# Another order of a pair's attention work, and other loads at the edges of three stages

## Chip, core and metric

One NeuronCore of a Trainium2 chip runs one program with three stages. The time is device microseconds of one execution. TensorE (PE) has one queue for matmuls and one for its weight loads, VectorE is DVE, ScalarE is ACT, GpSimd is POOL, and SyncE (SP) issues most of the DMAs.

## What is computed

For 64 images a patch embedding gives 196 tokens of 192 numbers. Then comes a retention layer and then a mixture of 8 experts with a capacity:

```python
h = tokens(x)                                  # 98 pairs of patches, weights of their own
q, k = xpos(n @ Wq, 1), xpos(n @ Wk, -1)       # n = layernorm(h); 6 heads of 128
s = (q @ k.T) * DQK ** -0.5 * decay_mask       # 196 x 196 for each head and image
o = groupnorm(s @ (n @ Wv))                    # 6 heads of 64, statistics over head and tokens
h = h + (o * silu(n @ Wg)) @ Wo
h = h + experts(layernorm(h))                  # routed by argmax, sorted, capacity, gelu
```

Everything is float32.

## The kernel before

`tokenize` walks over 98 steps in a ring of 7 slots of the buffer `patches`. A step's load holds pixels and weights (768 KB). ACT and DVE mix the channels of a step (`scale_first_channel`, `merge_channels`), PE multiplies (`product`), ACT copies the result out (`copy_h`), DVE counts statistics (`count`, which runs two steps behind the mixing) and normalizes, PE transposes into `xT`, and SP stores the rows to DRAM. `product` starts from a bias row (`brow`) that was worked out on DVE, written to DRAM by a POOL DMA (`bias_kept`) and is read back by SP (`load_bias`).

`attend` goes over 32 pairs of images. Its order is written out by hand: `pair(r, par)` exists once for each engine, and each engine runs the listed helpers strictly in that order, with semaphore waits inside them. Work of four pairs overlaps: in the pass of pair p also run the rest of p-1 (`gated`), the output product and residual of p-2 (`added`), and the routing of p-3 (`routed`).

The steps that the change moves are these. `project(p, n)`, n from 0 to 5, makes a query unit (n even) or a key unit (n odd) of head pair n // 2 in one of two accumulators, `pj[0]` and `pj[1]`. It has a wide part (128 rows, L770) and a narrow part (two times 64 rows, L778), and a flag says which comes first. ACT swaps halves into SBUF (`swap`, L964), POOL multiplies by the sine (`turn`, L1051), DVE multiplies by the cosine out of PSUM (`straighten`, L1133), and POOL adds the two (`rotate`, L1059). `scores(p, hp, i)` (L840, 64-row parts) needs both rotated units of its head pair, and there is one `s_bank`. `decay` (DVE, L1143) empties it, `outputs` (L854) multiplies with the values, `copy_outputs` (ACT, L972) empties that.

The group normalization of p-1 runs through DVE: `output_statistics`, `aggregate`, a small product on PE (`group_statistics`), `read_group_statistics`, `rsqrt_seed` and three `rsqrt_step`, `scale_groupnorm` (three small operations on tiles of 6 columns, L1205 to L1207, each waiting for the one before). ACT then runs `normalize_outputs` twice (L1005), and DVE `gate_outputs` (L1213), for which `project_out` (PE, L874) of the next pass waits. `shift_logits`, `choose_experts`, `weigh_tokens`, `read_prefix` and `place_tokens` route p-3 on DVE, and POOL then scatters its rows (`dispatch`, four indirect DMAs, L1066). Before DVE may overwrite such rows, `add_residual` waits until the dispatch of an earlier pair has landed:

```python
dve.wait_ge(rows_out, tail * 64 - 64)
```

At the end of `attend`, SP and ACT write nine empty tiles to DRAM (`mark_empty`), SP loads the first group's weights and tables, and then its rows. `experts` runs groups of tokens through two products. Each stage is one `Block`, and at its end all engines meet. POOL runs a DRAIN there.

Of the kernel before, what the change touches and what calls it, by code (L numbers as in the profile page):

```python
# [37 lines left out]
PARTS = 3  # L38
ROUNDS = HALF // RING
# [140 lines left out]
def tokenize(nc, a, h_dram, bias_dram, xT):  # L180

    with ExitStack() as ctx:
# [5 lines left out]

        PIXELS, WEIGHTS = 2 * C * KC * B, 2 * KC * D
        patches = sb("patches", [128, RING, PIXELS + WEIGHTS])  # L190
# [38 lines left out]
        block = ctx.enter_context(nc.Block())  # L229

        @block.sync
        def _(sp):
# [366 lines left out]
def attend(nc, a, h_dram, z_dram, xT, prob, count, groups, plan, first):  # L599
    with ExitStack() as ctx:  # L600
# [3 lines left out]
        def sem(name):  # L604
            return ctx.enter_context(nc.semaphore(name))

        UNITS = 2 * NP
        wqk = sb("wqk", [128, UNITS, 3, 128])
        wv = sb("wv", [128, 3, H * DV + E])
        wg = sb("wg", [128, 2, 3, 128])  # L610
        wo = sb("wo", [128, NP, E + D])
        gnw = sb("gnw", [128, NP])
        gnb = sb("gnb", [128, NP])
        sw = sb("sw", [DC, ND, E])
        swb = sb("swb", [128, 4, E])
        cos_t = sb("cos_t", [128, 2, N])
        sin_t = sb("sin_t", [128, 2, 2, N])
        mask = sb("mask", [128, H, WIDE])
        block64 = sb("block64", [128, 128])
        earlier = sb("earlier", [128, 128])  # L620
        earlier_b = sb("earlier_b", [128, 128], BF16)
        ones = sb("ones2", [128, 128], BF16)
        tid = sb("tid", [128, NT])
        expert, pick = sb("expert", [128, 4, E]), sb("pick", [128, 4, E])
# [8 lines left out]
        gate = sb("gate", [128, 2, NP, 2, N])  # L633
        gst = sb("gst", [128, NP, 2, 6])
# [6 lines left out]
        lst = sb("lst", [128, 4, 6])  # L641
        z = sb("logits", [128, 4, E])
        zmax = sb("zmax", [128, 4])
        ez = sb("ez", [128, 4, E])
        rank = sb("rank", [128, 4, E])
# [14 lines left out]
        QK_SLOT, G_SLOT = (0, 1, 0, 1, 1, 0), (0, 1)  # L660

        qk_weights_in, weights_in = sem("qk_weights_in"), sem("weights_in")
# [21 lines left out]
        block = ctx.enter_context(nc.Block())  # L684
        qk_loads = [(wqk, "Wqk"), (cos_t, "c_cos"), (sin_t, "c_sin")]
        loads = [(wv[:, :, 0:H * DV], "Wv"), (mask, "c_mask"), (wg, "Wg"), (wo[:, :, E:], "Wo"), (gnw, "gn_w"),
                 (gnb, "gn_b"), (sw, "sw"), (swb, "sb"), (block64, "c_block"), (earlier, "c_before"), (tid, "c_tid"),
                 (expert, "c_expert"), (pick, "c_pick"), (count, "c_region"), (centre, "c_centre"), (woT, "Wo_T")]
        QK_IN, ALL_IN = 16 * len(qk_loads), 16 * len(loads)
# [18 lines left out]
        def _(sp):  # L708
# [22 lines left out]
            for t, name in qk_loads:  # L731
                load_flat(t, name, qk_weights_in)
# [25 lines left out]
            first.load_tables(sp, a)  # L758
# [5 lines left out]
        def _(pe):  # L764
# [21 lines left out]
            def project(p, par, n, wide_first):  # L786
# [5 lines left out]
                elif n == 1:  # L792
                    if later(p):
                        pe.wait_ge(g_gated, p * 2)
                elif n < 4:
                    pe.wait_ge(qk_straight, p * 6 + (n - 1))
                elif n == 4:
                    pe.wait_ge(v_copied, p * 2 + 2)
                else:
                    pe.wait_ge(g_gated, p * 2 + 1)  # L800
# [5 lines left out]
            def values(p, par, i, wide_first):  # L806

                bank = pj[i]
# [1104 lines left out]
```

## Time and profile before

| | |
|---|---|
| three runs | 1930.35, 1932.57, 1932.86 us; median 1932.57 |
| profiled execution | 1931.93 us, its span 1930.0 us |
| PE busy | 1798.4 us (93%) |
| DVE busy | 1407.0 us (73%) |
| POOL busy | 1005.0 us (52%) |
| ACT busy | 739.0 us (38%) |

Tokens take from 0 to 241 us, attention to about 1450 us, the experts the rest. In the attention, PE is busy nearly all the time and the mean spacing of two pairs is constant over most of it, so that a fraction of a microsecond in a pair counts some thirty times, while an edge between two stages counts once.

### The profile page before, as it was taken

To read this page: it belongs to the slowest core of one execution; us is meant where nothing else is said; L and a number is where in the kernel's file an instruction comes from. 1 tells how busy PE (TensorE), PEld (TensorE's weight loads), DVE (VectorE), ACT (ScalarE), POOL (GpSimd) and SP (SyncE) were. 2 spreads that over 40 slices of the span, in tenths; PEclk is the share of its full clock that TensorE was granted. 3 is DMA by queue.
4 is the path that set the end of the run, shared out by engine and by line. 5 is a ranking of instruction groups with operands and counts; after the bars stand their busy time and mean duration, and the time that the engine had idled before them with its cause. 6 is when DMAs were issued, how large, how long until landed. Compare 5 with 4: busy or idle time off the path is not lost.

```text
span 1930.0 us, 35904 instructions
## 1 busy us (share of the span) xinstructions
PE 1798.4 (93%) x12250; PEld 1249.4 (65%) x12250; DVE 1407.0 (73%) x4210; ACT 739.0 (38%) x1800; POOL 1005.0 (52%) x702
## 2 busy tenths in 40 slices
PE   6878779999999999999999999999938999999998
PEld 3444446666666666666666666666627888888887
DVE  6888825777778778778777778777765777576664
ACT  4666613332333333333333333333313443444444
POOL 0000047677777777777776777777731222254442
PEclk9777779999999999999999999999978999999999
DMA  8999740000000000000000000000026565578765
GB/s 342 411 392 392 287 130 22 24 31 28 28 31 28 29 31 28 29 31 29 28 31 28 28 31 28 29 31 28 25 58 231 182 198 180 181 235 249 222 211 183
DMA packets 134836, 228.64 MB, mean 118 GB/s; under 512 B 35472, under 2 KB 103065, under 8 KB 134528
## 3 DMA queue, kind: packets, MB, share of 16 engines
q1 hardware_dynamic: 118704, 204.48, 31.2%
q0 software_dynamic: 14592, 20.88, 3.3%
q8 instruction: 98, 1.61, 0.3%
q10 hardware_dynamic: 1360, 1.00, 0.2%
q14 instruction: 82, 0.67, 0.1%
HBM read 181.11 MB, written 36.59 MB: 113 GB/s over the span
## 4 chain that ended last, share of the span: by engine, by line
PE 72%; DVE 9%; issue 2%; SPq 1%; DMA 1%; POOL 1%; ACT 0%; ACTq 0%; DVEq 0%; POOLq 0%
PE pj L770 19%; PE pj L778 10%; PE ffn_o L1712 10%; PE s_bank L840 8%; PE m_bank L874 7%; PE ffn_h L1695 7%; PE o_bank L854 5%; PE ffn_h L1699 4%; DVE att_rot L1133 3%; DVE prob L1261 2%; DVE att_lst L1231 2%; PE ffn_x L1683 1%; DVE att_row L1234 1%; POOL att_rot L1059 0%; DMA att_sin_t<-in_c_sin 0%
## 5 line engine op out<-in xcount | busy, mean ns | idle before, releaser
L1051 POOL TENSOR_TENSOR att_swapped<-att_swapped,att_sin_t 128x784 f32<-128x784 f32 x192 | 355.0, 1849 | 411.0 <-ACT att_swapped L964 410.2
L1059 POOL TENSOR_TENSOR att_rot<-att_rot,att_swapped 128x784 f32<-128x784 f32 x192 | 355.6, 1853 | 66.0 <-DVE att_rot L1133 60.5
L770 PE MATMUL pj<-att_x,att_wqk 128*128 128x392 f32 x768 | 299.5, 513 | 10.3 <-DMA att_sin_t<-in_c_sin 10.3
L964 ACT ACTIVATE att_swapped<-pj 128x784 f32<-128x784 f32 x192 | 158.0, 823 | 374.9 <-PE pj L778 293.4
L840 PEld LDWEIGHTS s_bank<-att_rot 64*128 64x128 f32 (+1 forms) x3072 | 211.6, 162 | 60.2 <-issue 9.5
L1808 POOL DMA_INDIRECT out<-ffn_y,ffn_token x105 | 106.1, 1010 | 256.2 <-DVE ffn_y L1558 240.0
L1782 ACT ACTIVATE xT<-ffn_h,xT 128x256 f32<-128x256 f32 (+1 forms) x342 | 130.7, 459 | 260.5 <-PE ffn_h L1699 259.4
L1143 DVE TENSOR_TENSOR att_sm<-s_bank,att_mask 128x528 f32<-128x528 f32 x192 | 135.7, 707 | 119.8 <-PE s_bank L840 112.9
L840 PE MATMUL s_bank<-att_rot 64*128 64x196 f32 (+1 forms) x3072 | 211.3, 276 | 5.4 <-POOL att_rot L1059 5.4
L1712 PE MATMUL ffn_o<-xT 128*128 128x192 f32 x1260 | 215.5, 327 | 0.1
L1133 DVE TENSOR_TENSOR att_rot<-pj,att_cos_t 128x784 f32<-128x784 f32 x192 | 186.0, 969 | 39.2 <-ACT att_swapped L964 37.8
L770 PEld LDWEIGHTS pj<-att_x,att_wqk 128*128 128x128 f32 x768 | 135.5, 190 | 115.7 <-issue 37.6
L1712 PEld LDWEIGHTS ffn_o<-xT 128*128 128x128 f32 x1260 | 203.4, 190 | 0.3 <-issue 0.3
L1066 POOL DMA_INDIRECT dispatched<-att_row,att_slot_i x128 | 135.2, 1057 | 108.0 <-DVE att_slot_i L1276 75.9
L778 PE MATMUL pj<-att_x,att_wqk 64*128 64x392 f32 x768 | 176.0, 535 | 0.0
L874 PE MATMUL m_bank<-att_wo,att_cc 128*128 128x200 f32 (+1 forms) x768 | 145.7, 340 | 11.2 <-DVE att_cc L1213 10.3
L426 PE MATMUL tok<-tok_patches,tok_mix 128*64 128x192 f32 x784 | 120.3, 445 | 37.9 <-DVE tok_mix L372 37.2
L1695 PE MATMUL ffn_h<-xT 128*128 128x256 f32 (+1 forms) x684 | 149.8, 369 | 1.1 <-ACT xT L1773 0.8
L874 PEld LDWEIGHTS m_bank<-att_wo,att_cc 128*128 128x128 f32 (+1 forms) x768 | 118.7, 167 | 32.0 <-DVE att_cc L1213 10.6
L1695 PEld LDWEIGHTS ffn_h<-xT 128*128 128x128 f32 x684 | 121.4, 192 | 15.5 <-issue 1.1
L372 DVE SCALAR_TENSOR_TENSOR tok_mix<-tok_patches,tok_mwb,tok_mix 128x128 f32<-128x128 f32 x392 | 120.0, 348 | 8.5 <-ACT tok_mix L301 3.5
L972 ACT ACTIVATE att_cc<-o_bank 128x392 f32<-128x392 f32 x96 | 47.2, 491 | 179.1 <-PE o_bank L854 179.1
(192 smaller groups left out, 2729.9 us busy)
## 6 DMA issues: line engine op xcount, KB each, us to landing
tok_patches<-in_patches SPq DMA_DIRECT2D x98, 768.0 KB, 7.3
xT<-in_w SPq DMA_DIRECT2D x114, 576.0 KB
att_x<-xT SPq DMA_DIRECT2D x32, 392.0 KB, 2.8
h_rows<-tok_hs SPq DMA_DIRECT2D x98, 96.5 KB, 6.7
xT<-dispatched SPq DMA_DIRECT2D x48, 196.0 KB, 2.5
att_hres<-h_rows SPq DMA_DIRECT2D x32, 193.0 KB
xT<-in_b SPq DMA_DIRECT2D x57, 96.0 KB
ffn_fix_rows<-dispatched SPq DMA_DIRECT2D x24, 196.0 KB, 2.6
```

Source lines behind the costliest of these rows:

```text
L770: ins = pe.matmul(out(side), lhs(side, slice(0, 128), 1 - side, side), rhs(side, slice(0, 128), 1 - side, side), start=first, stop=not first)
L778: ins = pe.matmul(out(side), lhs(side, at, side, 2), rhs(side, at, side, 2), start=first, stop=not first)
L840: ins = pe.matmul(s_bank[0:keys.stop - keys.start, j, t * N:t * N + N - keys.start], k[:, keys], q[:, keys.start:N], start=(part == 0), st ...
L874: ins = pe.matmul(m_bank[0:rows.stop - rows.start, t * (E + D):(t + 1) * (E + D)], cc[:, par, m, i, rows], wo[:, m], start=(m == 0), stop= ...
L964: act.activation(swapped[:, n % 2].rearrange("p t i n -> p t (i n)"), pj[QK_SLOT[n]][:, ::-1, 0:2 * N], ACT.Copy).then_inc(qk_swapped, 1)
L1051: pool.tensor_tensor(swapped[:, n % 2], swapped[:, n % 2], sin_t[:, n % 2].unsqueeze(2).broadcast_to([128, 2, 2, N]), ALU.mult).then_inc(q ...
L1059: pool.tensor_tensor(dst, dst, swapped[:, n % 2], ALU.add).then_inc(qk_rotated, 1)
L1066: pool.indirect_dma_start(z_dram, bass.IndirectOffsetOnAxis(ap=slot_i[0:n, par, t:t + 1], axis=0), row[0:n, par, t, E:], None).then_inc(ro ...
L1133: dve.tensor_tensor(rot[:, head_slot(par, n // 2), n % 2], pj[QK_SLOT[n]][:, :, 0:2 * N].rearrange("p t (i n) -> p t i n", i=2), cos_t[:, ...
L1143: dve.tensor_tensor(sm[:, i], s_bank[:, :, 0:WIDE], mask[:, 2 * hp:2 * hp + 2], ALU.mult).then_inc(s_decayed, 1)
L1695: pe.matmul(h_out(m)[:, 0:n], w1[:, s, m * 128:(m + 1) * 128], xfT[:, s, 1 - m % 2, 0:n], start=(m < 4), stop=False, skip_group_check=True)
L1712: ins = pe.matmul(o_bank[(i * S + s) % 2][:, t * D:(t + 1) * D], hid[:, s, m, t * 128:(t + 1) * 128], w2[:, s, m], start=(m == 0), stop=(m ...
```

## The change

At the edges: `tokenize` issues all seven first loads before it waits for the bias. The attention's large weights no longer have buffers of their own. They live in the ring `patches`, and `AttentionWeights.load_after` issues their loads in the tokens' last round, when the slots below them are done with. Twelve small loads stay in `attend`. The experts' tables are loaded ahead of `mark_empty`. The three blocks end without POOL's drain.

In a pair: the values take `pj[0]` and the gates `pj[1]`. PE makes query and key units 0 to 3, then values 0, unit 4, values 1, gates 0, unit 5, gates 1. Scores of a pair stand after a narrow part, and where possible before one. On DVE the routing's first steps come first, the rsqrt steps are spread out, and `scale_groupnorm` comes after the last `straighten`. On ACT both `normalize_outputs` come after the second `half_tanh`. On POOL `dispatch` goes from after the fourth rotation to the pair's end.

```diff
-        block = ctx.enter_context(nc.Block())
+        block = ctx.enter_context(nc.Block(no_gpsimd_drain=True))     # in all three stages
...
             load(0, 0)
...
-            load(1, 1)
-            load(2, 2)
-            load(3, 3)
+            for s in range(1, RING):
+                load(s, s)
             sp.wait_ge(bias_kept, 16)
             for s in range(RING):
                 load_bias(s, s)
-                if s >= 4:
-                    load(s, s)
...
             for s in range(RING):
                 store_rooted(ROUNDS - 1, s)
+                early.load_after(sp, a, s)
...
+    def load_after(self, sp, a, s):
+        if s == 1:
+            self.load(sp, a, "Wqk", self.wqk, self.qk_in)
+            self.load(sp, a, "c_cos", self.cos_t, self.qk_in)
+        elif s == 2:
+            self.load(sp, a, "c_sin", self.sin_t, self.qk_in)
+            self.load(sp, a, "Wo", self.wo[:, :, E:], self.others_in)
+        elif s == 3:
+            self.load(sp, a, "Wv", self.wv[:, :, 0:H * DV], self.others_in)
+        elif s == 4:
+            self.load(sp, a, "c_mask", self.mask, self.others_in)
+        elif s == 5:
+            self.load(sp, a, "Wg", self.wg, self.others_in)
...
-        QK_SLOT, G_SLOT = (0, 1, 0, 1, 1, 0), (0, 1)
+        QK_SLOT, V_SLOT, G_SLOT = (0, 1, 0, 1, 1, 0), (0, 0), (1, 1)
...
             load_x(0, 0)
-            for t, name in qk_loads:
-                load_flat(t, name, qk_weights_in)
             load_x(1, 1)
...
+            sp.wait_ge(ends_ready, 1)
+            first.load_tables(sp, a)
             mark_empty(sp, range(0, E // 2))
             sp.wait_ge(pairs_planned, 1)
             first.load_weights(sp, a, groups, 0)
-            first.load_tables(sp, a)
```

PE's order of a pair (the lists of p, p-1, p-2 and p-3 joined, conditions left out):

```diff
 project 0, scores(p-1, 2, 0), project 1, project_out(p-2, 0)
-scores(p-1, 2, 1), project 2, outputs(p-1, 2), project_out(p-2, 1), project 3
-scores(p, 0, 0), values 0, prefix(p-3), group_statistics(p-1), values 1
-scores(p, 0, 1), gates 0, project 4, scores(p, 1, 0), outputs(p, 0)
-project 5, scores(p, 1, 1), gates 1, outputs(p, 1)
+project 2, scores(p-1, 2, 1), project 3, project_out(p-2, 1), values 0
+scores(p, 0, 0), outputs(p-1, 2), project 4, scores(p, 0, 1), values 1
+group_statistics(p-1), prefix(p-3), gates 0, scores(p, 1, 0), outputs(p, 0)
+project 5, scores(p, 1, 1), gates 1, outputs(p, 1)
```

The other engines, in the same manner:

```diff
 ACT
-swap 0, swap 1, copy_outputs(p-1, 2), swap 2, exponentiate, swap 3, copy_values 0, copy_values 1
-half_tanh 0, swap 4, swap 5, copy_outputs 0, normalize(p-1, 0), half_tanh 1, normalize(p-1, 1)
+swap 0 to 3, copy_outputs(p-1, 2), exponentiate, copy_values 0, swap 4, copy_values 1
+half_tanh 0, copy_outputs 0, swap 5, half_tanh 1, normalize(p-1, 0), normalize(p-1, 1)
 copy_outputs 1
 POOL
-turn 0, scale_logits, turn 1, rotate 0, rotate 1, turn 2, rotate 2, turn 3, rotate 3
-dispatch(p-3), turn 4, rotate 4, turn 5, rotate 5
+turn 0, scale_logits, rotate 0, turn 1, rotate 1, turn 2, turn 3, rotate 2, rotate 3
+turn 4, rotate 4, turn 5, rotate 5, dispatch(p-3)
 DVE, the end of a pair
-..., rsqrt_seed, three rsqrt_step, gates 0, scale_groupnorm, straighten 4, decay(1, 0)
-scale_rows, decay(1, 1), straighten 5, gates 1, gate_outputs(p-1), output_statistics(p, 0)
+..., decay(1, 0), read_prefix, two rsqrt_step, decay(1, 1), straighten 5, scale_groupnorm
+gates 1, output_statistics(p, 0), place_tokens(p-3), scale_rows, gate_outputs(p-1)
 DVE, the start of the next
-decay(p-1, 2, 0), shift_logits(p-3), straighten 0, add_residual(p-2, 0), ...
+shift_logits(p-3), choose_experts(p-3), straighten 0, decay(p-1, 2, 0), straighten 1
+add_residual(p-2, 0), decay(p-1, 2, 1), straighten 2, ...
```

## Rows read from the trace of the kernel before

**Rows 1.** Busy time by stretch: start and end, length, engines with counts, granted clock, DMA

```profile
50.00:100.00 50.00, 41.08 (x239) 21.19 (x239) 44.80 (x176) 33.31 (x132) 0.00 (x0) 0.73 1.03 409
...
350.00:1300.00 950.00, 938.07 (x6798) 609.66 (x6794) 728.51 (x1916) 315.56 (x584) 701.30 (x450) 1.00 0.09 29
```

**Rows 2.** Timeline of PE, a pair: start, length, operation, count, [idle before <- releaser]

```profile
821.97 1.58 PE L770 MATMUL pj<-att_x,att_wqk 128*128 128x392 f32 x4
823.48 0.93 PE L778 MATMUL pj<-att_x,att_wqk 64*128 64x392 f32 x4
...
836.03 1.48 PE L770 MATMUL pj<-att_x,att_wqk 128*128 128x392 f32 x4
837.44 0.93 PE L778 MATMUL pj<-att_x,att_wqk 64*128 64x392 f32 x4
838.20 1.07 PE L840 MATMUL s_bank<-att_rot 64*128 64x196 f32 x16
839.11 0.87 PE L778 MATMUL pj<-att_wv,att_x 64*128 64x392 f32 x4
...
842.43 1.58 PE L770 MATMUL pj<-att_wv,att_x 128*128 128x392 f32 x4 [0.38 <-DVE att_rot L1133]
...
854.35 1.07 PE L840 MATMUL s_bank<-att_rot 64*128 64x196 f32 x16
855.35 0.93 PE L770 MATMUL pj<-att_x,att_wg 128*128 128x196 f32 x4
...
857.80 1.58 PE L770 MATMUL pj<-att_x,att_wqk 128*128 128x392 f32 x4
```

**Rows 3.** Timeline of ACT, late in the same pair

```profile
854.56 0.82 ACT L964 ACTIVATE att_swapped<-pj 128x784 f32<-128x784 f32 x1 [3.52 <-PE pj L778]
```

**Rows 4.** Timeline of POOL in the same pair

```profile
825.36 1.84 POOL L1051 TENSOR_TENSOR att_swapped<-att_swapped,att_sin_t 128x784 f32<-128x784 f32 x1 [1.94 <-ACT att_swapped L964]
...
846.07 1.01 POOL L1066 DMA_INDIRECT dispatched<-att_row,att_slot_i  x1 [1.71 <-DVE att_slot_i L1276]
...
851.24 1.86 POOL L1051 TENSOR_TENSOR att_swapped<-att_swapped,att_sin_t 128x784 f32<-128x784 f32 x1
...
855.46 1.86 POOL L1051 TENSOR_TENSOR att_swapped<-att_swapped,att_sin_t 128x784 f32<-128x784 f32 x1 [0.44 <-ACT att_swapped L964]
857.40 1.85 POOL L1059 TENSOR_TENSOR att_rot<-att_rot,att_swapped 128x784 f32<-128x784 f32 x1
```

**Rows 5.** Timeline of DVE in the same pair and at the last pairs

```profile
825.99 1.26 DVE L1240 TENSOR_TENSOR att_logits<-att_row,att_ny 128x32 f32<-128x32 f32 x1
827.29 0.19 DVE L1241 TENSOR_TENSOR att_logits<-att_logits,att_swb 128x32 f32<-128x32 f32 x1
...
1402.56 0.18 DVE L1240 TENSOR_TENSOR att_logits<-att_row,att_ny 128x32 f32<-128x32 f32 x1
...
1419.50 1.38 DVE L1213 SCALAR_TENSOR_TENSOR att_cc<-att_cc,att_gate 128x1176 f32<-128x1176 f32 x1 [2.75 <-ACT att_cc L1005]
```

**Rows 6.** Timeline of PE at the start, at the edge and at the last pairs

```profile
15.49 0.32 PE L422 MATMUL tok<-tok_brow,tok_halves_b 6*128 6x192 bf16 x1 [15.49 <-DMA tok_brow<-bias_rows]
...
250.24 2.98 PE L770 MATMUL pj<-att_x,att_wqk 128*128 128x392 f32 x4 [10.27 <-DMA att_sin_t<-in_c_sin]
...
1420.94 4.10 PE L874 MATMUL m_bank<-att_wo,att_cc 128*128 128x200 f32 x12 [10.28 <-DVE att_cc L1213]
```

**Rows 7.** DMA issues: queue, count, KB each, median us from issue to landing

```profile
dispatched<-att_row,att_slot_i POOLq DMA_INDIRECT x128, 2.9
...
att_gnw<-in_gn_w SPq DMA_DIRECT2D x1, 1.5 KB, 9.5
```

**Rows 8.** Timeline of DVE, first count and first instructions of the attention stage

```profile
17.69 0.36 DVE L383 BATCH_NORM_STATS2 tok_st<-tok_hs 128x6 f32<-128x192 f32 x1 [2.81 <-ACT tok_hs L310]
...
244.59 0.17 DVE L1115 MEMSET att_ones<- 128x128 bf16 x1
```

**Rows 9.** The end of the last stage: duration ns min/median/max, first and last start

```profile
L1376 POOLq DRAIN  x1: 4379/4379/4379, 1925.4 to 1925.4; - x1
```

More of the change, by code:

```diff
@@ L596, in load_tables, with attend @@
         sp.dma_start(self.tid[:, 0], a["c_tid"]).then_inc(self.tables_in, 16)
-def attend(nc, a, h_dram, z_dram, xT, prob, count, groups, plan, first):
+def attend(nc, a, h_dram, z_dram, xT, prob, count, groups, plan, first, early):
     with ExitStack() as ctx:
@@ L682, in attend @@
         chain_sem, alone = sem("att_chain"), sem("att_alone")
[L684 to L689, printed above, removed]
+        block = ctx.enter_context(nc.Block(no_gpsimd_drain=True))
+        loads = [(gnw, "gn_w"), (gnb, "gn_b"), (sw, "sw"), (swb, "sb"), (block64, "c_block"), (earlier, "c_before"),
+                 (tid, "c_tid"), (expert, "c_expert"), (pick, "c_pick"), (count, "c_region"), (centre, "c_centre"),
+                 (woT, "Wo_T")]
+        QK_IN, ALL_IN = 16 * 3, 16 * (4 + len(loads))
         def live(q):
@@ L916, in pair @@
                     project_out(p - 2, par, 0)
+                if now:
+                    project(p, par, 2, True)
                 if gated:
@@ L919, in pair @@
                 if now:
-                    project(p, par, 2, False)
-                if gated:
-                    outputs(p - 1, 2)
+                    project(p, par, 3, False)
                 if added:
@@ L925, in pair @@
                 if now:
-                    project(p, par, 3, True)
-                    scores(p, par, 0, 0)
                     if not later(p):
@@ L930, in pair @@
                         fold_switch()
-                    values(p, par, 0, False)
+                    values(p, par, 0, True)
+                    scores(p, par, 0, 0)
+                if gated:
+                    outputs(p - 1, 2)
+                if now:
+                    project(p, par, 4, True)
+                    scores(p, par, 0, 1)
+                    values(p, par, 1, False)
+                if gated:
+                    group_statistics(p - 1)
                 if routed:
                     prefix(p - 3)
-                if gated:
-                    group_statistics(p - 1)
                 if now:
-                    values(p, par, 1, True)
-                    scores(p, par, 0, 1)
-                    gates(p, par, 0, False)
-                    project(p, par, 4, True)
+                    gates(p, par, 0, True)
                     scores(p, par, 1, 0)
@@ L1280, in pair @@
                 now, gated, added, routed = live(p), live(p - 1), live(p - 2), live(p - 3)
+                if routed:
+                    shift_logits(p - 3, 1 - par)
+                    choose_experts(p - 3)
+                if now:
+                    straighten(p, par, 0)
                 if gated:
                     decay(p - 1, 2, 0)
-                if routed:
-                    shift_logits(p - 3, 1 - par)
                 if now:
-                    straighten(p, par, 0)
+                    straighten(p, par, 1)
                 if added:
@@ L1330, in pair @@
                 if now:
-                    gates(p, par, 0)
+                    decay(p, 1, 1)
+                    straighten(p, par, 5)
                 if gated:
```

171 lines of the change are left out of this document (91 added, 80 removed).

## Prediction

> **What bounds the kernel now.** I read the busy time by stretch first. From 350 to 1300 us PE is busy 938 of 950 us, at full clock, and DVE 729, POOL 701, ACT 316 [rows 1]. A pair therefore costs what PE's products cost, as long as no chain through the other engines comes round more slowly. In the tokens (50 to 100 us) it is DVE that is full, 44.8 of 50 us, and what delays DVE there delays the stage; the DMA engines move 409 GB/s beside it [rows 1]. I then read PE's timeline over one pair. Its period is 857.80 - 821.97 = 35.83 us, and there is one wait in it, 0.38 us, where the second values product waits for a `straighten` [rows 2]. So 0.38 us is all that PE can win from waits; the rest must come from its products' spacing, and anything more than that must be a loss. Last I read the other engines' timelines late in the pair [rows 3 to 5], since the change moves work there, and the three places where PE visibly starts late: 15.49 us for the bias row, 10.27 us before attention, 10.28 us at the last pairs [rows 6].
>
> **The pair, if nothing waits.** Removed: the 0.38. Scores between two 64-row parts go to the next product after 0.91 us (838.20 to 839.11), beside a 128-row part after 1.00 (854.35 to 855.35) [rows 2]. Two of the six scores get better neighbours: 0.2 less, rounded up. A 128-row part beside `outputs` takes 1.51 (821.97 to 823.48), else 1.41 (836.03 to 837.44) [rows 2]; one fewer stands so, 0.10 less. I take 0.25 for both, against 0.05 for other shifts the other way. Nominal: 35.83 - 0.38 - 0.25 = 35.20 us.
>
> **The chain that comes round.** I count from the start of scores(p, 1, 1), which follows unit 5 before and after. Before, the swap of unit 5 starts at +0.21 [rows 3], its turn runs from +1.11 to +2.97, its rotate from +3.05 to +4.90 [rows 4]. These stay. New is that `scale_groupnorm`, three small operations of DVE each waiting for the last, stands right behind `straighten 5`, so it meets turn 5 and rotate 5 on POOL.
>
> What does such a meeting cost? The trace has it elsewhere. L1240, a small operation that reads two SBUF tiles, takes 0.18 us when POOL is idle (1402.56) and 1.26 us when it starts beside a turn that ends at 827.20; it ends at 827.25, when the turn has ended [rows 4, 5]. So DVE's operation waits for POOL's to end. The next one started 0.04 us later [rows 5], and rotate follows turn after 0.08 [rows 4]. Which comes first when POOL has a second large operation ready, no row shows. Bounds: the first of the three ends with the turn in either case (about +3.0); the other two follow at once (+3.4), or wait for the rotate (second at +4.95, third at +5.16). I take the later, since the rows show DVE held for as long as POOL's operation runs, and rotate is issued in the very gap in which the second operation would have to start and read. The Trainium skill, SBUF — State Buffer, section "Who interferes with whom", and its part "SBUF: two separate sides" say that the port pair shared by VectorE and GpSimd is an exclusive lock, held by whoever starts first for its whole instruction, and that a VectorE operation with two SBUF inputs takes part in it. By that rule the third operation ends behind the rotate, and the sum stays as it is; L1240's 1.26 against 0.18 agrees with it.
>
> From +5.16: both `normalize_outputs` now come after the second `half_tanh`, so nothing of them is done early; six of them take 2.75 plus 0.04 (the idle time before 1419.50) [rows 5], to +7.98. `gate_outputs` starts then, and PE's `project_out` 1.44 later (1419.50 to 1420.94) [rows 5, 6]: +9.42. Nominally PE is there at 8.77: 3.35 to the next project 0 (3.45 less 0.10), 1.51 + 0.77 for it, 0.91 scores, 0.81 + 1.42 for project 1. So PE waits 0.65. Then the second place: DVE must run `gate_outputs` (its 1.38 overlap the next by 0.08: to +9.28), then `shift_logits` and `choose_experts`, now both ahead of `straighten 0`, seven operations spaced about 0.21, to +10.73, then `straighten 0` (0.97 each time, and 0.06 to start) to +11.76, for which project 2 waits. Nominally project 2 starts at 8.77 + 2.13 = 10.90 (`project_out` ran from 833.90 to the 836.03 of [rows 2]). From project 2 to the next scores(p, 1, 1) PE has 35.20 - 10.90 = 24.30. The round: 11.76 + 24.30 = 36.06 us against 35.83, +0.22. Over 29 full pairs that is 6.4, and 0.6 for the first one in which routing and gating meet: **+7.0**. Nothing hides it, since PE is the engine that waits.
>
> **Dispatch at the pair's end.** Four indirect DMAs hold POOL from 846.07 to 851.24, 5.17 us [rows 4]. Now they start when the slots are ready behind `place_tokens`: about +7.7, to +12.8. Queued behind them on POOL are turn 0 (1.86), `scale_logits` (0.25) and rotate 0 (1.85) of the next pair; swap 2 waits for rotate 0, and straighten 2 for swap 2: +18.7. PE's values 0 waits for that, and has 16.86 to scores(1,1): 35.56. That is 0.5 below 36.06, so it costs nothing, but the cover is thin. Left where they were, POOL's 5.17 us lay between rotate 3 and turn 4. `add_residual` now waits for rows that were dispatched in the pass before; they land 2.9 us after issue [rows 7], some 15.7 at the latest, and the buffer's turn comes at about 11 to 14 for an older dispatch: 0.
>
> **Start.** Loads 4 to 6 are now issued ahead of the bias row on SP's queue. Does a small load wait for large ones issued before it? The 1.5 KB of `att_gnw`, queued behind the weights, took 9.5 us [rows 7]. Three loads of 768 KB at 409 GB/s [rows 1] are 5.8 us. PE's first product waits for the bias row at 15.49 [rows 6], DVE's first count for the product at 17.69 [rows 8], and DVE bounds the stage. Loads 4 to 6 start in part before 15, so I take **+4.7**, between 0 (the row passes the loads) and +5.8.
>
> **Edge to attention.** PE's start at 250.24 waited for a table that was loaded inside the stage [rows 6]. Now the weights come during the last round, and the next thing late is DVE's memsets, which end at 244.76 [rows 8], 3.7 us after the stage began. But the mask and the gates' weights (1.2 MB, 2.9 us at 409 GB/s) stand in SP's queue ahead of the last store, which the block's end waits for. 244.8 + 2.9 = 247.7: **-2.5**, between 0 and -5.5. POOL's drain here lies beside this wait: 0.
>
> **First pairs.** One more product, values 0 (2.2 us, from 1.41 + 0.8 [rows 2]), stands ahead of the first scores, which wait there for rotations: **-2.2**, between -4 and 0.
>
> **Last pairs.** PE waits there for the chain through DVE (10.28 us [rows 6]). `place_tokens` now comes behind the three rsqrt steps, nine operations spaced some 0.205, 1.85 us, in each of three passes: **+5.6**, between +3 and +7. The tables loaded ahead of the empty tiles move no wait of PE that I can see: 0.
>
> **End.** POOL's DRAIN runs from 1925.4 for 4.38 us, and the other engines end with it [rows 9]. Taken away: **-4.3**, between -4.4 and 0.
>
> **Sum.** 7.0 + 4.7 - 2.5 - 2.2 + 5.6 - 4.3 = +8.3 on the profiled execution's 1931.93: **1940**. The median of the runs is 0.64 above that execution, which I leave out. With the bounds of the single terms this case gives 1932 to 1948.
>
> **Rivals.** *A, faster.* The three small operations pass between turn 5 and rotate 5. Then the scale is ready 1.73 earlier, the round takes 34.33, below PE's own 35.20, and a pair costs 35.20: -0.63 x 29 = -18.3 instead of +7.0. The last pairs then cost 4.5. Sum -18.1: 1914. It decides as soon as more than 0.86 of the 1.73 is saved. For it: 0.04 us between DVE's operations against 0.08 between POOL's [rows 4, 5]. Against it: an operation has to read within that gap, not only start. The Trainium skill, SBUF — State Buffer, section "A bandwidth-pool intuition that's wrong (but worth ruling out)", says that GpSimd stays blocked until some 115 ns behind VectorE's end. By that rule DVE's next operation, 0.04 us behind, would be in first each time; no run here shows it.
>
> *B, about no change.* The bias row passes the loads (start 0 instead of 4.7): +3.6, 1935.5. Against it is the 9.5 us of [rows 7], which another cause may explain.
>
> *C, slower by more.* The slots come 1.05 later, because `gate_outputs` or another two-input operation holds POOL off or is held. Then values 0 sets the round, at 36.6: 0.77 x 29 = 22.3 instead of 6.4, sum +24.2, 1956. It decides from 0.5 us on.
>
> **How the numbers follow.** My forecast has 0.45, A 0.29, B 0.13, C 0.13. What a measurement of this kernel can tell from no change is about 0.2%, 3.9 us. Faster is A and a little of B: 0.31. The forecast's lower end and most of B are within 0.2%: 0.16. Slower: 0.53. The range must reach to A, and leaves out C's upper part: 1911 to 1951; the likeliest case alone has 1932 to 1948.
>
> **What the profile after would show.** The spacing of two pairs: 36.06 (forecast), 35.20 (A), 36.6 (C). The second or third operation of `scale_groupnorm` about 1.9 us long (forecast), all under 0.3 behind the first (A). PE waiting about 0.65 at `project_out` for `gate_outputs` and a little at project 2 for straighten 0 (forecast); at values 0 (C); nowhere (A). The first product at about 20 us; PE's start in attention about 3.7 us behind the stage's begin instead of 9.2; no DRAIN at the end. I would be wrong if another product of PE waits each pair, for a buffer of which I assumed that it is free.

## The result and the profile after

The changed kernel takes 1936.96 us (median of 14 runs, 1934.71 to 1940.02), the kernel before 1931.78 in the same runs: a ratio of 1.0027, 95% interval 1.0019 to 1.0034. It is slower by 5.2 us. Its profiled execution took 1938.81 us, 1.9 above that median, with a span of 1936.7, 6.7 more than the span before.

Where the 6.7 us arise is read from the lag of the same event behind the kernel before (times in us; the last column is what a lag adds to the one above it):

| event | before | after | lag | added here |
|---|---|---|---|---|
| last product of the tokens ends | 240.0 | 243.7 | 3.7 | +3.7 |
| first product of attention | 250.24 | 254.21 | 4.0 | +0.3 |
| second `outputs` of pair 0 | 288.6 | 294.3 | 5.7 | +1.7 |
| second `outputs` of pair 31 | 1397.74 | 1400.80 | 3.1 | -2.6 |
| last product of attention ends | 1436.2 | 1445.0 | 8.8 | +5.7 |
| first product of the experts | 1454.47 | 1464.82 | 10.4 | +1.6 |
| last product of the experts ends | 1921.3 | 1932.4 | 11.1 | +0.7 |
| end of the span | 1930.0 | 1936.7 | 6.7 | -4.4 |

Over the middle of attention PE is as full as before [rows 1]:

```profile
350.00:1300.00 950.00, 936.17 (x6810) 607.86 (x6808) 700.71 (x1928) 322.42 (x585) 697.17 (x444) 1.00 0.09 29
```

One pair of PE's timeline, beside [rows 2]:

```profile
821.98 1.58 PE L795 MATMUL pj<-att_x,patches 128*128 128x392 f32 x4
...
824.25 1.07 PE L870 MATMUL s_bank<-att_rot 64*128 64x196 f32 x16
...
831.55 1.58 PE L795 MATMUL pj<-att_x,patches 128*128 128x392 f32 x4
833.45 2.30 PE L906 MATMUL m_bank<-patches,att_cc 128*128 128x200 f32 x12 [0.31 <-DVE att_cc L1243]
835.84 1.58 PE L795 MATMUL pj<-att_x,patches 128*128 128x392 f32 x4
...
857.72 1.58 PE L795 MATMUL pj<-att_x,patches 128*128 128x392 f32 x4
```

The period is 35.74 us against 35.83. The wait for `straighten` in the second values product is gone, and `project_out` now waits for `gate_outputs`, as forecast. The view of PE's waits puts that at 0.3 us a pair (sum, times, longest):

```profile
PE m_bank L906 <- DVE att_cc L1243: 8.2, 27, 0.3
```

Its cause is on DVE's and POOL's timelines, beside [rows 4, 5]. The three small operations of `scale_groupnorm` are L1235 to L1237; turn 5 is L1082, rotate 5 is L1090:

```profile
826.94 0.32 DVE L1235 TENSOR_TENSOR att_ga<-att_ny,att_gnw 128x6 f32<-128x6 f32 x1
827.29 0.17 DVE L1236 TENSOR_TENSOR att_gb<-att_gm,att_ga 128x6 f32<-128x6 f32 x1
827.49 1.70 DVE L1237 TENSOR_TENSOR att_gb<-att_gnb,att_gb 128x6 f32<-128x6 f32 x1
```

```profile
825.37 1.86 POOL L1082 TENSOR_TENSOR att_swapped<-att_swapped,patches 128x784 f32<-128x784 f32 x1 [5.63 <-ACT att_swapped L998]
827.31 1.85 POOL L1090 TENSOR_TENSOR att_rot<-att_rot,att_swapped 128x784 f32<-128x784 f32 x1
831.54 1.01 POOL L1097 DMA_INDIRECT dispatched<-att_row,att_slot_i  x1 [2.38 <-DVE att_slot_i L1306]
832.86 1.51 POOL L1097 DMA_INDIRECT dispatched<-att_row,att_slot_i  x1 [0.31 <-issue]
```

The first operation ends 0.03 us after the turn (827.23), the second slips in and takes its usual 0.17, the third ends 0.03 us after the rotate (829.16). It is so in every pair, in all 28 of this stretch between 1691 and 1703 ns (the view of one line: minimum, median, maximum):

```profile
L1237 DVE TENSOR_TENSOR att_gb<-att_gnb,att_gb x28: 1691/1695/1703, 398.5 to 1366.0; 128x6 f32<-128x6 f32 x28
```

At the edges, PE's first product, its first product of attention, and its wait inside the first pair, where the switch weights are folded (beside [rows 6]):

```profile
20.62 0.31 PE L464 MATMUL tok<-tok_brow,tok_halves_b 6*128 6x192 bf16 x1 [20.62 <-DMA tok_brow<-bias_rows]
...
254.21 2.95 PE L795 MATMUL pj<-att_x,patches 128*128 128x392 f32 x4 [10.52 <-DVE att_ones L1145]
...
271.12 0.59 PE L919 MATMUL o_bank<-patches,att_cc 128*128 128x8 f32 x2 [4.30 <-DVE patches L1153]
```

SP's queue there: the tokens' last store is issued at 242.96, and the next stage's first load, behind the end of the block, at 250.42, 7.5 us later.

```profile
242.96 0.47 SPq L290 DMA_DIRECT2D h_rows<-tok_hs  x1
250.42 1.31 SPq L736 DMA_DIRECT2D att_x<-xT  x2
```

At the last pairs, PE's two first `project_out` (beside 1420.94 of [rows 6]), and DVE's first residual, which waits for dispatched rows to land. Before, the project_out that stands at 1407.72 here took 2.30; between 1408 and 1413 the granted clock is 0.51, so about the lower of TensorE's two levels (1.2 of 2.4 GHz), behind a wait of 3.05 us:

```profile
1407.72 4.37 PE L906 MATMUL m_bank<-patches,att_cc 128*128 128x200 f32 x12 [3.05 <-DVE att_cc L1243]
...
1429.56 4.17 PE L906 MATMUL m_bank<-patches,att_cc 128*128 128x200 f32 x12 [8.29 <-DVE att_cc L1243]
```

```profile
1408.00:1413.00 5.00, 5.00 (x18) 3.95 (x20) 1.63 (x6) 0.00 (x0) 3.00 (x4) 0.51 0.15 42
```

```profile
1413.24 0.57 DVE L1255 TENSOR_TENSOR att_row<-m_bank,att_hres 128x400 f32<-128x400 f32 x1 [3.44 <-DMA dispatched<-att_row,att_slot_i]
```

### The profile page after: what moved, and what is told of

Read it like the earlier page. It is cut to its first block, busy times and chain, and to the rows that moved or that the text cites. A ratio compares the mean times of both kernels' runs of the same rounds, so it can differ in the third digit from the quotient of the medians.

```text
span 1936.7 us, 35855 instructions
## 1 busy us (share of the span) xinstructions
PE 1794.3 (93%) x12250; PEld 1248.3 (64%) x12250; DVE 1377.9 (71%) x4210; ACT 746.5 (39%) x1800; POOL 1008.2 (52%) x702
## 4 chain that ended last, share of the span: by engine, by line
PE 66%; DVE 12%; ACT 4%; issue 3%; POOL 1%; DMA 1%; SPq 0%; DVEq 0%; POOLq 0%; ACTq 0%
PE pj L795 17%; PE ffn_o L1742 10%; PE pj L803 9%; PE s_bank L870 8%; PE ffn_h L1725 7%; PE ffn_h L1729 4%; PE m_bank L906 4%; ACT att_cc L1039 4%; PE o_bank L886 3%; DVE att_rot L1163 3%; DVE att_gb L1237 3%; DVE att_cc L1243 2%; PE ffn_x L1713 2%; POOL dispatched L1097 1%; DMA dispatched<-att_row,att_slot_i 0%
## 5 line engine op out<-in xcount | busy, mean ns | idle before, releaser
L1082 POOL TENSOR_TENSOR att_swapped<-att_swapped,patches 128x784 f32<-128x784 f32 x192 | 354.0, 1851 | 453.9 <-ACT att_swapped L998 453.0
L795 PE MATMUL pj<-att_x,patches 128*128 128x392 f32 (+1 forms) x1024 | 384.5, 498 | 14.8 <-DVE att_ones L1145 10.5
L1090 POOL TENSOR_TENSOR att_rot<-att_rot,att_swapped 128x784 f32<-128x784 f32 x192 | 353.0, 1845 | 10.5 <-DVE att_rot L1163 2.8
L795 PEld LDWEIGHTS pj<-att_x,patches 128*128 128x128 f32 x1024 | 172.7, 189 | 139.3 <-issue 54.9
L1163 DVE TENSOR_TENSOR att_rot<-pj,patches 128x784 f32<-128x784 f32 x192 | 185.9, 968 | 89.7 <-ACT att_swapped L998 83.4
L803 PE MATMUL pj<-att_x,patches 64*128 64x392 f32 (+1 forms) x1024 | 223.0, 513 | 0.0
L1173 DVE TENSOR_TENSOR att_sm<-s_bank,patches 128x528 f32<-128x528 f32 x192 | 134.7, 702 | 68.5 <-PE s_bank L870 37.8
L906 PE MATMUL m_bank<-patches,att_cc 128*128 128x200 f32 (+1 forms) x768 | 147.9, 344 | 22.7 <-DVE att_cc L1243 20.5
L906 PEld LDWEIGHTS m_bank<-patches,att_cc 128*128 128x128 f32 (+1 forms) x768 | 120.0, 168 | 61.2 <-DVE att_cc L1243 39.5
L468 PE MATMUL tok<-patches,tok_mix 128*64 128x192 f32 x784 | 120.1, 445 | 37.4 <-DVE tok_mix L414 36.8
L414 DVE SCALAR_TENSOR_TENSOR tok_mix<-patches,tok_mwb,tok_mix 128x128 f32<-128x128 f32 x392 | 119.9, 347 | 7.1 <-ACT tok_mix L343 2.5
```

Of the source, the lines that this page charges most:

```text
L795: ins = pe.matmul(out(side), lhs(side, slice(0, 128), 1 - side, side), rhs(side, slice(0, 128), 1 - side, side), start=first, stop=not first)
L803: ins = pe.matmul(out(side), lhs(side, at, side, 2), rhs(side, at, side, 2), start=first, stop=not first)
L906: ins = pe.matmul(m_bank[0:rows.stop - rows.start, t * (E + D):(t + 1) * (E + D)], cc[:, par, m, i, rows], wo[:, m], start=(m == 0), stop= ...
L1082: pool.tensor_tensor(swapped[:, n % 2], swapped[:, n % 2], sin_t[:, n % 2].unsqueeze(2).broadcast_to([128, 2, 2, N]), ALU.mult).then_inc(q ...
L1090: pool.tensor_tensor(dst, dst, swapped[:, n % 2], ALU.add).then_inc(qk_rotated, 1)
L1163: dve.tensor_tensor(rot[:, head_slot(par, n // 2), n % 2], pj[QK_SLOT[n]][:, :, 0:2 * N].rearrange("p t (i n) -> p t i n", i=2), cos_t[:, ...
```

## The experiments

Each time stands beside runs of the kernel before on the same chip; before was 1931.69, 1931.78, 1931.03 and 1930.88 us in the four groups.

### The scale ahead of the rotations (e1_scale_early)

```diff
+                if gated:
+                    scale_groupnorm(p - 1)
                 if now:
                     decay(p, 1, 1)
                     straighten(p, par, 5)
-                if gated:
-                    scale_groupnorm(p - 1)
-                if now:
                     gates(p, par, 1)
```

> The changed kernel with one move: DVE's three small scale_groupnorm operations stand right behind the last rsqrt step, ahead of decay(p,1,1) and straighten 5, where POOL has not begun turn 5. Theory (the third operation waits for POOL's rotate 5, and the scale is what the pair's chain waits for): all three take 0.2 us or less, the 1.70 of the third is gone, PE's two waits in a pair (0.31 at project_out, 0.09 at project 2) go, the pair goes from 35.74 to about 35.34, and 29 pairs give about 11.6 us: about 1925.4, against 1936.96 of the changed kernel. Rival (normalize_outputs is bound by the second half_tanh, or gate_outputs by rotate 5 in its turn): the operations get short, the pair stays at 35.74, about 1937.

Measured: 1909.77 us, ratio 0.9885 (0.987 to 0.990), 27.2 less than the changed kernel. The three operations on DVE, and a pair of PE's timeline:

```profile
847.34 0.17 DVE L1235 TENSOR_TENSOR att_ga<-att_ny,att_gnw 128x6 f32<-128x6 f32 x1
847.54 0.17 DVE L1236 TENSOR_TENSOR att_gb<-att_gm,att_ga 128x6 f32<-128x6 f32 x1
847.74 0.17 DVE L1237 TENSOR_TENSOR att_gb<-att_gnb,att_gb 128x6 f32<-128x6 f32 x1
```

```profile
815.40 1.58 PE L795 MATMUL pj<-att_x,patches 128*128 128x392 f32 x4
...
819.39 1.58 PE L795 MATMUL pj<-att_x,patches 128*128 128x392 f32 x4
820.82 2.19 PE L906 MATMUL m_bank<-patches,att_cc 128*128 128x200 f32 x12
822.85 1.48 PE L795 MATMUL pj<-att_x,patches 128*128 128x392 f32 x4
...
850.21 1.58 PE L795 MATMUL pj<-att_x,patches 128*128 128x392 f32 x4
```

The period is 34.81, not the 35.34 expected, so the held scale cost 0.93 us a pair, over twice what the waits showed (0.31 and a gap of 0.09). Most of it sits in the spacing of two starts: from project 1's wide part to `project_out` 1.43 here and 1.90 in the changed kernel, from there to project 2 2.03 and 2.39. The waits drawn for PE in this trace are thus less than what was lost.

### Two of three behind the straighten (e9_two_behind)

Here `scale_groupnorm` keeps its first operation alone, and the other two are a helper of their own, `shift_groupnorm`.

```diff
+                if gated:
+                    scale_groupnorm(p - 1)
                 if now:
                     decay(p, 1, 1)
                     straighten(p, par, 5)
                 if gated:
-                    scale_groupnorm(p - 1)
+                    shift_groupnorm(p - 1)
```

> The changed kernel in which the first of the three scale_groupnorm operations is moved ahead of decay(p,1,1), and the other two stay behind straighten 5. Theory (an operation held by turn 5 ends with it, exactly one more passes before rotate 5 holds the next): both pass, the last of them takes 0.17 us instead of 1.70, the scale is ready some 1.5 us earlier, PE has no wait left, the pair is 34.8, the time about 1910 as with all three moved. Rival (the last of the chain is always held by the rotate, or no more than the held one passes): the last takes 1.7, the pair stays near 35.7, about 1937.

Measured: 1916.54 us, 0.9918 (0.9904 to 0.9933). On DVE (with `gate_outputs`, L1246), POOL and PE:

```profile
816.75 0.30 DVE L1239 TENSOR_TENSOR att_gb<-att_gm,att_ga 128x6 f32<-128x6 f32 x1
817.08 0.17 DVE L1240 TENSOR_TENSOR att_gb<-att_gnb,att_gb 128x6 f32<-128x6 f32 x1
...
820.08 1.38 DVE L1246 SCALAR_TENSOR_TENSOR att_cc<-att_cc,patches 128x1176 f32<-128x1176 f32 x1 [0.57 <-ACT att_cc L1039]
```

```profile
820.27 2.08 POOL L1097 DMA_INDIRECT dispatched<-att_row,att_slot_i  x1 [1.31 <-DVE att_slot_i L1309]
```

```profile
830.12 2.19 PE L906 MATMUL m_bank<-patches,att_cc 128*128 128x200 f32 x12
832.31 1.58 PE L795 MATMUL pj<-patches,att_x 128*128 128x392 f32 x4
```

The same operation that took 1.70 as third takes 0.17 as second, 27 times of 27. So behind a held operation one more passes here, and with three in the chain the last was held 28 times of 28. The pair is 35.08, 0.27 above 34.81: now values 0 is late (2.19 behind `project_out` instead of 2.03, and its own first part takes longer). The likely reason is the first dispatch DMA, which takes 2.08 beside `gate_outputs` instead of 1.01, with the next pair's turns behind it; no run moved that alone. It is the prediction's rival C, at a smaller size. DVE also stands 3.3 us a pair before the first residual, until dispatched rows have landed (sum, times, longest):

```profile
DVE att_row L1258 <- DMA dispatched<-att_row,att_slot_i: 85.2, 26, 6.0
```

### The dispatch moved alone (e8_dispatch_alone, e11_choose_early)

In the kernel before, on POOL (`dispatch`), and for the second run alone also on DVE (`choose_experts`):

```diff
-                if routed:
-                    dispatch(p - 3, 1 - par)
                 if now:
                     turn(p, 4)
                     rotate(p, par, 4)
                     turn(p, 5)
                     rotate(p, par, 5)
+                if routed:
+                    dispatch(p - 3, 1 - par)
...
                     shift_logits(p - 3, 1 - par)
+                    choose_experts(p - 3)
...
-                if routed:
-                    choose_experts(p - 3)
```

> The kernel before with one part of the change alone: the dispatch moved from behind rotate 3 to the pair's end. Theory (POOL has room there, the first turn of the next pair starts some 3 us later and only the first swaps follow it): pairs stay at 35.83, the time at that of before, 1931.7, within 2. Rival (POOL's queue gets late and PE waits for a straighten that waits for a swap that waits for a rotate): 0.5 us or more in a pair, 15 us or more in all, 1946 or over.

Measured: 2081.68 us, 1.0771 (1.0756 to 1.0787): the theory was wrong, and the rival right in its direction (15 us or more) but not in its size or, as shown below, its path. A pair takes 40.2 or 41.9 us. On DVE, POOL and PE:

```profile
851.10 0.57 DVE L1225 TENSOR_TENSOR att_row<-m_bank,att_hres 128x400 f32<-128x400 f32 x1 [4.16 <-DMA dispatched<-att_row,att_slot_i]
...
853.62 4.58 DVE L1249 SCALAR_TENSOR_TENSOR att_rank<-att_logits,att_expert 128x32 f32<-128x32 f32 x1
```

```profile
852.71 3.65 POOL L1059 TENSOR_TENSOR att_rot<-att_rot,att_swapped 128x784 f32<-128x784 f32 x2
856.32 1.83 POOL L1051 TENSOR_TENSOR att_swapped<-att_swapped,att_sin_t 128x784 f32<-128x784 f32 x1
```

```profile
861.39 0.94 PE L778 MATMUL pj<-att_wv,att_x 64*128 64x392 f32 x4 [2.07 <-DVE att_rot L1133]
862.26 2.98 PE L770 MATMUL pj<-att_wv,att_x 128*128 128x392 f32 x4
```

The late dispatch piles POOL's work up: two rotates and a turn that wait for nothing run without a gap (852.71 to 858.15), and the first operation of `choose_experts` is held through all three, to 858.20. Everything behind it on DVE, the straightens that PE waits for, is late.

The clock adds to it. Behind PE's wait the wide part at 862.26 takes 2.98 us instead of 1.58, at a granted clock of 0.54 (862 to 864). Over the middle of attention the clock is 0.95, where the changed kernel, and the next run too, have 1.00:

```profile
350.00:1300.00 950.00, 877.77 (x5998) 557.99 (x5994) 682.24 (x1694) 281.13 (x518) 632.68 (x394) 0.95 0.08 26
```

As an estimate, 5% of a pair of 41 us are some 2 of the 5.2 us that a pair is longer than before.

> The kernel before with the dispatch at the pair's end and, on DVE, choose_experts right behind shift_logits as in the changed kernel. Theory (with the dispatch alone a pair took 40.2 to 41.9, because choose_experts' first operation met three large operations of POOL in a row and DVE stood 4.6 us in it): that operation takes 0.2 us again, a pair 36 to 37.5, the time 1937 to 1981. Rival (DVE is late because add_residual waits for the dispatched rows to land): the pair stays at 40 or more, the time near 2080.

Measured: 1967.28 us, 1.0195 (1.0179 to 1.0211), a pair of 36.95, as expected of the first theory. The groups of L1249 in both runs, the last with the dispatch alone (count, busy us, mean ns):

```profile
L1249 DVE SCALAR_TENSOR_TENSOR att_rank<-att_logits,att_expert 128x32 f32<-128x32 f32 x25 | 4.8, 192 | 0.9
```

```profile
L1249 DVE SCALAR_TENSOR_TENSOR att_rank<-att_logits,att_expert 128x32 f32<-128x32 f32 x23 | 110.8, 4818 | 0.0
```

114 of the 150 us go with the place of `choose_experts`, the lower clock among them. The other 36 us stay: the pair is still 1.1 us above the kernel before's, and DVE waits 3.3 us a pair there for the dispatched rows.

### The bias rows first (e2_bias_first)

```diff
-            for s in range(1, RING):
+            for s in range(1, 4):
                 load(s, s)
...
                 load_bias(s, s)
+                if s >= 4:
+                    load(s, s)
```

> The changed kernel with loads 4 to 6 issued behind the bias rows again. Theory (the bias row waited in SP's queue behind three loads): the first product starts at 15.5 instead of 20.6, of which the changed kernel's token stage had 3.7 left at its last product: about 1933.2. Rival 1 (nothing of it was made up): 5.1 less, 1931.9. Rival 2 (the stage's end is set by the weights' loads ahead of the last store, which now also come earlier or not): no change, 1937.

Measured: 1932.79 us, 1.0006 (0.9997 to 1.0015), 4.2 less. The first product starts at 15.30:

```profile
15.30 0.31 PE L466 MATMUL tok<-tok_brow,tok_halves_b 6*128 6x192 bf16 x1 [15.30 <-DMA tok_brow<-bias_rows]
```

### The edge to attention (e3_stores_first, e5_x_first)

```diff
                 store_rooted(ROUNDS - 1, s)
+                if s <= 1:
+                    early.load_after(sp, a, s)
+            for s in range(2, RING):
                 early.load_after(sp, a, s)
```

> The changed kernel with all early loads but Wqk and the cosine issued behind the last of the tokens' seven stores instead of between them. Theory (the block's end waits for the last store, which landed some 7 us after its issue because about 2 MB of loads stood ahead of it): the store lands some 2.5 us after its issue, the stage ends near 245.7 instead of 250.4, PE's first product of attention starts near 249.5 instead of 254.2, about 1932.3. Rival (the loads that now come later hold up the sine table or the fold of the switch weights, for which PE waited 4.3 us): PE starts or stops later there by as much, about 1937.

Measured: 1937.8 us, 1.0030 (1.0019 to 1.0040), no gain. The stage ends earlier, the tokens are asked for at 246.70, but they stand behind the weights and land just before PE's start:

```profile
246.70 1.36 SPq L739 DMA_DIRECT2D att_x<-xT  x2
```

```profile
254.17 2.95 PE L798 MATMUL pj<-att_x,patches 128*128 128x392 f32 x4 [10.13 <-DMA att_x<-xT]
```

The wait went to the next thing in the same queue. The next run leaves `load_after` in its place with Wqk, cosine and sine alone, and issues the rest (Wv, mask, Wg, Wo) behind those tokens:

```diff
             load_x(0, 0)
             load_x(1, 1)
+            early.load_others(sp, a)
```

> The changed kernel in which only Wqk, the cosine and the sine come early; Wo, Wv, the mask and Wg are issued in attention behind the first two loads of tokens. Theory (each thing that PE waits for at this edge, the stage's end, then the first tokens, waits in SP's queue behind some 2 MB of weights): the stage ends near 246, the tokens land in 3 us, PE starts near 249.7 instead of 254.2: 4.5 less, 1932.5. Rival (the weights that now land last hold up the fold of the switch weights as much longer): PE starts earlier and waits longer there, about 1937.

Measured: 1933.01 us, 1.0004 (0.9995 to 1.0013), 3.95 less. PE starts at 250.53:

```profile
250.53 2.95 PE L795 MATMUL pj<-att_x,patches 128*128 128x392 f32 x4 [5.62 <-DVE att_ones L1145]
```

### The drain alone (e4_no_drain)

The kernel before with `no_gpsimd_drain=True` in its three blocks.

> The kernel before with POOL's drain left out at the end of the three stages and nothing else changed. Theory (only the last drain, 4.38 us, lies on the path): 4.4 less than before, about 1927.4, and both inner edges as they were. Rival 1 (the drain at the end of attention holds the experts' first rows up too): up to 10 us less. Rival 2 (what the drain waited for ends the execution anyway): no change, 1931.8.

Measured: 1928.92 us, 0.9986 (0.9977 to 0.9995), 2.8 less; 4.4 is at the interval's edge. In the profiled execution 4.29 us lie between the last product and the end, against 8.70 before, and PE's wait at the edge to attention is as it was (10.07 against 10.27).

### The last passes in the old order (e6_tail_old)

In the changed kernel's last three passes, which have no products of their own, DVE keeps the order of the kernel before, and PE has `outputs` ahead of the second `project_out`.

> The changed kernel whose last three passes, those without products of their own, run in the order of the kernel before on DVE, and with outputs ahead of the second project_out on PE. If place_tokens behind the rsqrt steps made the last pairs longer, as predicted: 5.6 less, 1931.4. If what lengthened them is that gate_outputs and the dispatch come late in the last full pair (DVE waited 3.4 us there for dispatched rows to land), which this leaves as it is: at most 3 less, 1934 to 1937.

Measured: 1939.67 us, 1.0036 (1.0024 to 1.0049), no gain. From the second `outputs` of pair 31 to the last product of attention it takes 44.3 us, as in the changed kernel (44.2) and unlike before (38.4). So `place_tokens` behind the rsqrt steps is not what lengthens the tail (this stretch from pair 31 on). Moving the dispatch alone is enough: 44.4 in e8_dispatch_alone and 45.2 in e11_choose_early. In the latter nothing else is late, the first `project_out` starts 3.8 us into the stretch as before, and the steps can be read. The first residual stands 4.30 us on DVE until the rows have landed. `outputs` then waits for the `decay` behind it, and PE goes on at a granted clock of 0.50 (1438 to 1443). On DVE, then on PE, and on PE before:

```profile
1437.78 0.57 DVE L1225 TENSOR_TENSOR att_row<-m_bank,att_hres 128x400 f32<-128x400 f32 x1 [4.30 <-DMA dispatched<-att_row,att_slot_i]
```

```profile
1439.55 2.03 PE L854 MATMUL o_bank<-att_sm,att_v 128*64 128x196 f32 x16 [5.20 <-DVE att_sm L1143]
1441.51 3.50 PE L874 MATMUL m_bank<-att_wo,att_cc 128*128 128x200 f32 x12
```

```profile
1405.76 1.13 PE L854 MATMUL o_bank<-att_sm,att_v 128*64 128x196 f32 x16 [0.81 <-DVE att_sm L1143]
1406.82 2.30 PE L874 MATMUL m_bank<-att_wo,att_cc 128*128 128x200 f32 x12
```

The wait is 4.4 us longer and the two products 2.1, together 6.5 of the 6.7 us by which the stretch is longer than before.

### The moves together, and the last passes once more (e7_three, e10_fold, e13_tail)

The first has the edits of e1, e2 and e5. The second adds, on DVE:

```diff
+                    if not later(p):
+                        keep_switch()
                     straighten(p, par, 2)
...
                     straighten(p, par, 3)
-                    if not later(p):
-                        keep_switch()
```

> The changed kernel with the three moves that made it faster one by one: scale_groupnorm ahead of decay(p,1,1), the bias rows ahead of loads 4 to 6, and only Wqk, cosine and sine loaded early. If they are independent (27.2, 4.2 and 3.95 less): 1936.96 - 35.3 = 1901.6. If the first product's 5 us and the edge's 4.5 us are the same time, given back once: about 1905.5.

> The same three moves, and keep_switch of the first pair ahead of straighten 2 instead of behind straighten 3 on DVE. Theory (PE's 4.3 us before the fold's second half are DVE standing in straighten 2 and 3, which wait for POOL's rotations): the wait is under 1 us, 3 to 4 us less than the run beside it, about 1898. Rival (straighten 2 is late by the same time and values 0 waits for it instead): no change, about 1901.6.

Measured: 1899.73 us, 0.9835 (0.9822 to 0.9849), and 1895.89, 0.9817 (0.9803 to 0.983). The moves add up, and the wait in the fold is 0.3:

```profile
PE o_bank L921 <- DVE patches L1155: 0.3, 1, 0.3
```

The last run adds to the second, in the last passes, on PE and then on DVE:

```diff
                     scores(p - 1, 1 - par, 2, 1)
+                    if not now:
+                        outputs(p - 1, 2)
+                        group_statistics(p - 1)
...
                     output_statistics(p - 1, 1 - par, 1)
+                    if not now:
+                        output_statistics(p - 1, 1 - par, 2).then_inc(stats_taken, 1)
+                        aggregate(p - 1)
+                        square_means()
                 if added:
+                    if not now:
+                        add_residual(p - 2, par, 0)
                     add_residual(p - 2, par, 1)
```

> The version with the three moves and the early keep_switch, whose last passes (those without products of their own) run decay(2,1), both output_statistics, aggregate and square_means ahead of the first add_residual on DVE, and outputs and group_statistics ahead of the second project_out on PE. Theory (the tail is 6 us longer than before because add_residual stands on DVE until the dispatched rows of an earlier pair have landed, and the group normalization of the last pair is queued behind it): from the last product of pair 31 to the last product of attention 42 instead of 44.9 us, about 1893. Rival (the routing behind the residual is what ends last, wherever the normalization stands): 44.9 stays, 1895.9.

Measured: 1896.29 us, 0.9821 (0.9807 to 0.9834). No gain: the tail is 44.4 us, against 44.9, and the first `project_out` of pair 31 still starts some 29 us after the second `outputs` of that pair. The residual's place ahead of `aggregate` is not it. The run does not clear the residual itself: both `add_residual` still stand ahead of `read_group_statistics` and the rsqrt steps, so the normalization of the last pair is behind them as before.

## Why the prediction came out right

The time forecast was 1940 and slower; it is 1936.96 and slower. In the profiled execution +6.9 us were added where +8.3 were forecast, by the medians +5.2. But the largest term was wrong, and others made up for it: the pairs came out 9.6 us lower than forecast, and the edge, the first pairs and what follows attention 9.0 higher. That the sum is close is luck. The narrow range of 1932 to 1948 is not worked out in the prediction either: the bounds of its terms, added up, give 1928 to 1952.

**The pair, if nothing waits**: forecast 35.20, in fact 34.81 (the scale early). This is the step that failed. Two things were missed. The wait shown as 0.38 took about 0.53 of PE's time: the last group-statistics product is followed after 0.75 us before, and after 0.22 now (by another product, so this is an estimate). And `project_out`, with query, key and values products on both sides instead of scores or `outputs` on one, takes 2.03 instead of 2.13, twice; the remaining 0.3, about the 0.25 forecast, are narrow parts and other neighbours.

**The chain that comes round**: forecast 0.86 us above the nominal pair, measured 0.93. The mechanism was right: DVE's small operations wait for POOL, and PE for them at `project_out` and at project 2. One detail was not. The second operation passes between turn and rotate; only the third is held. The scale was ready at +4.94 instead of +5.16, the round is 35.74 instead of 36.06. (The step from +5.16 to +7.98 is right, but 2.75 and 0.04 make 2.79 and not 2.82.) Together with the first term: -2.6 instead of +7.0, 0.09 less in 29 pairs. Single pairs nearly cancel in this: the first in which routing and gating meet takes 37.33 after and 35.84 before (+1.5, where 0.6 was forecast), and one long pair in the middle 38.17 after and 39.85 before, for a reason that is not known.

The rule in the Trainium skill, SBUF — State Buffer, "SBUF: two separate sides", that whoever starts first holds the shared port pair for its whole instruction, agrees with the 1.70 beside a rotate. Who comes next when POOL has another operation ready, as in the 4.58 through three of them, it does not say. The 115 ns of its section "A bandwidth-pool intuition that's wrong (but worth ruling out)" were measured on a DMA's descriptors beside a `tensor_copy`. Carried over to these operations, as rival A did, they don't hold: the third operation is issued 0.03 us behind the second and is held all the same.

**Rival A** needed both the second and the third operation to pass, and only the second did. e9_two_behind shows what it would have been worth, a pair of 35.08, and that there something like C, the late dispatch, comes next.

**Dispatch at the pair's end**: taken as 0 in the new order, the wait for landed rows too. In the full pairs that holds for PE while the scale is late. In the last pairs it does not, see below. And I had not seen what it costs in the old order: 150 us, and still 36 with `choose_experts` out of POOL's way.

**Start**: +4.7 forecast, the first product is 5.1 late, 3.7 are left at the tokens' last product; taken back, 4.2 us. The mechanism was right, the size a little large.

**Edge**: -2.5 forecast, +0.3 measured. The last store waited behind weights not 2.9 us but about 5: 7.5 from its issue to the next stage, against 2.6 before. e5_x_first shows that 4 to 5 us were to be had.

**First pairs**: -2.2 forecast, +1.7 measured. I had not seen that the fold now stands ahead of the first scores, while DVE does its copy only behind two straightens that wait for POOL (4.30 us). e10_fold gives 3.8 back.

**Last pairs**: +5.6 forecast, +5.7 measured, for the wrong reason: e6_tail_old leaves it. Here the step that failed is the 0 for the dispatch, whose rows the first residual waits for (3.44 us here). In e11_choose_early that wait, and the clock behind it, make up nearly all of the loss. In the changed kernel a second delay runs beside it: `gate_outputs` is late by the held scale, PE waits 3.05 us, and `project_out` takes 4.37 at the lower clock, to 1412.1, while the rows land at about 1413.2. With the scale early (e1_scale_early) the stretch is still 44.9. No run took the wait for the rows away alone. The 1.6 us to the first product of the experts, and 0.7 in them, I had not forecast; the last dispatches on POOL end later by about as much as attention does, and I did not test it.

**End**: -4.3 forecast, -4.4 in the profiled execution; the drain left out alone gave 2.8 by the medians.

## What to carry to other kernels

Place small two-input operations of VectorE by GpSimd's timeline, not by VectorE's: three of 0.17 us cost 0.93 us a pair where they met a turn and a rotate, and none of it some 2 us earlier. Judge a reordering in the order it comes with: the dispatch's new place costs 150 us alone, 36 with `choose_experts` moved, and in the changed kernel no wait of PE in a full pair but some 6 us at the last ones. Look at the granted clock when PE has begun to wait: part of the 150 us was slower products. When a load is taken off a wait, see what is next in its queue: the last store, then the tokens, waited for the same weights.

## What the runs showed of the hardware

In these runs an operation of DVE held by POOL ended 0.03 us after POOL's, and one more passed where POOL's next waited for the one before (0.08 us between turn 5 and rotate 5). Where POOL's operations waited for nothing, there was no gap, and DVE stood 4.8 us on average in one operation of 0.19. It goes the other way as well: an indirect DMA's instruction on POOL took 2.08 or 1.51 us beside `gate_outputs`, and 0.98 to 1.11 otherwise. The waits drawn for PE were less than what was lost, 0.31 of 0.93 us. And PE's granted clock fell to about its lower level in three places where PE had waited: 0.54 behind 2.07 us (e8_dispatch_alone), 0.51 behind 3.05 (the changed kernel's last pairs), 0.50 at 5.20 (e11_choose_early).
